# Weights of a 16-entry table: sixteen compares and multiply-adds against a binary tree on index bits

### Which function is being tuned?

```python
def _ghost_linear(x, idx, lut):
    w = lut[idx]                       # 16 float32 values, int32 indices 0..15
    return jnp.einsum('bsh,oh->bso', x, w)

xn = _layernorm(x)                     # x: 4 x 256 x 256, 1024 tokens of 256
s = _L0_attn_ref(xn, W_qkv, W_out)     # linear attention: phi, two running sums, a quotient
gate = _ghost_linear(xn, gate_idx, lut)    # gate_idx, up_idx: 688 x 256
up = _ghost_linear(xn, up_idx, lut)
g = _silu(_ghost_linear(_silu(gate) * up, down_idx, lut))   # down_idx: 256 x 688
x = x + s * g
...                                    # layer 1: attention and a top-6 mixture of 64 experts
```

### Which lines change?

Gate, up and the last two of the six column tiles of down are now looked up by a binary tree: a mask of the lowest index bit picks between two neighbouring values by AND and XOR (8 leaves), and 7 predicated copies, steered by the other three bits, merge them. TensorE's decode of the down table shrinks from 1536 to 1024 elements a partition, and of its sixteen sets of scaled identities ScalarE makes ten. The column tiles are now 128, 128, 128, 128, 112 and 64 wide; the last tile's gate and up share one matmul. The index tables of gate and up come interleaved by tile, the first expert weights are loaded after the look-up (its scratch lies in their place), and two down tiles of the second half move ahead of the first attention output.

```diff
-FT = -(-INTER // P)
+F_END = (P, 2 * P, 3 * P, 4 * P, INTER - P // 2, INTER)
+FT = len(F_END)
+BITS = 4
+BY_POOL = 6
-        CUT = [(0, 2 * P), (2 * P, 4 * P), (4 * P, INTER)]
+        CUT = [(0, 4 * P), (4 * P, 8 * P), (8 * P, 2 * INTER)]
-        WD_BANKS = FT * D // 512
+        WD_BANKS = 2
+        WD_F = WD_BANKS * 512 // D
...
+            sp.wait_ge(s_dec, len(CUT) + 1)
             for u in range(UNROLL):
                 load_weights(u, u)
...
-            for k in range(LUT):
+            pool.sem_inc(s_pieces)
+            for k in range(BY_POOL):
                 for i in range(PIECES):
                     ins = pool.tensor_scalar(diag[:, k, i], ident_b[:], lut_p[:, i, k:k + 1], None, ALU.mult)
                 ins.then_inc(s_diag, 1)
...
+            act.wait_ge(s_pieces, 1)
+            for k in range(BY_POOL, LUT):
+                for i in range(PIECES):
+                    ins = act.activation(diag[:, k, i], ident_b[:], ACT.Copy, scale=lut_p[:, i, k:k + 1])
+                ins.then_inc(s_diag_a, 1)
...
-                for g in range(2):
+                for first, last, bank in ((0, m, 0), (m, 2 * m, 1)) if f < FT - 1 else ((0, 2 * m, 0),):
                     for c in range(DC):
-                        mm = pe.matmul(ps[0:m, 2 * (j % 2) + g], wgu0[:, g, c, f * P:f * P + m],
+                        mm = pe.matmul(ps[0:last - first, 2 * (j % 2) + bank], wgu0[:, c, lo + first:lo + last],
                                        xT[:, c, half[hf]], start=c == 0, stop=c == DC - 1)
...
+            pe.wait_ge(s_h, len(GU) - 1)
+            downs(range(TH))
+            pe.wait_ge(s_h, len(GU))
+            downs(range(TH, TH + 2))
+            outs(0)
+            downs(range(TH + 2, NT))
+            if stage:
+                transposes(lambda t: rows[:, t, 0], s_xn1, range(TH))
+            outs(1)
...
-                    if k + 1 < LUT:
-                        dve.tensor_scalar(mask(k + 1), idx, float(k + 1), None, ALU.is_equal)
-                    ins = dve.scalar_tensor_tensor(acc, mask(k), lut[:, k:k + 1], acc, ALU.mult, ALU.add)
...
+                def leaf(b, i, ready=None):
+                    if ready is not None:
+                        dve.wait_ge(s_tree, base + ready)
+                    done(dve.tensor_scalar(value[b].bitcast(U32), low, lut_x[:, i:i + 1],
+                                           lut[:, 2 * i:2 * i + 1].bitcast(U32), ALU.bitwise_and, ALU.bitwise_xor))
+
+                def merge(b, i, c, ready, last=False):
+                    dve.wait_ge(s_tree, base + ready)
+                    done(dve.copy_predicated(value[b], bit[i], value[c]), last)
...
+                done(dve.tensor_scalar(low, bits, 31, 31, ALU.logical_shift_left, ALU.arith_shift_right))
+                for b in range(1, BITS):
+                    done(dve.tensor_scalar(buf(4 + b).bitcast(U32), bits, 1 << b, None, ALU.bitwise_and))
+                leaf(0, 0, 1)
...
+                merge(0, 3, 1, 18, last=True)
...
+            dve.wait_ge(s_gidx[0], 16)
+            look_up(*cut(0), {n: (mask_down,) for n in (13, 15, 17)})
+            dve.wait_ge(s_gidx[1], 16)
+            look_up(*cut(1), {n: (mask_down,) for n in range(4, 17)})
+            look_up(*cut(2), inner_at((9, 0), (15, 1)))
+            dve.wait_ge(s_drest, 32)
+            look_up(didx[:, WD_F:], wd0[:, WD_F:], inner_at((2, 2), (9, 3), (16, 4)))
```

More of the change, by code:

```diff
@@ L11 @@
+import functools
+import itertools
 from contextlib import ExitStack
@@ L20 @@
 U32 = mybir.dt.uint32
+U8 = mybir.dt.uint8
 ALU = mybir.AluOpType
@@ L39 @@
 PIECES = 3
-FT = -(-INTER // P)
+F_END = (P, 2 * P, 3 * P, 4 * P, INTER - P // 2, INTER)
+FT = len(F_END)
+BITS = 4
+BY_POOL = 6
+TREE_OPS = 18
+DMASKS = 3
 QKV_ORDER = [2, 3, 0, 1, 4, 5]
@@ L69, in fsize, with fstart, program @@
 def fsize(t):
-    return min(P, INTER - t * P)
+    return F_END[t] - (F_END[t - 1] if t else 0)
+def fstart(t):
+    return F_END[t] - fsize(t)
 def fssize(t):
     return min(P, FS - t * P)
-def program(nc, x_d, wqkv_d, wout_d, lut_d, gidx_d, uidx_d, didx_d, wq_d, wk_d, wv_d, wo_d,
+def program(nc, x_d, wqkv_d, wout_d, lut_d, guidx_d, didx_d, wq_d, wk_d, wv_d, wo_d,
             gate_d, wgu_d, wda_d, wdc_d, shg_d, shu_d, shd_d, out_d, stage=2):
@@ L96, in program @@
         R = sb("R", [P, 12900])
-        gu_idx = R[:, 0:2752].bitcast(I32).rearrange("p (g c o) -> p g c o", g=2, c=DC)
+        gu_idx = R[:, 0:2752].bitcast(I32).rearrange("p (c o) -> p c o", c=DC)
         didx = R[:, 2752:4288].bitcast(I32).rearrange("p (f o) -> p f o", f=FT)
[L99 to L103, removed]
+        bdidx = R[:, 4288:4800].bitcast(BF16)
+        dmask = R[:, 4800:4800 + DMASKS * 512].bitcast(BF16).rearrange("p (b n) -> p b n", b=DMASKS)
+        diag = R[:, 6336:6336 + LUT * PIECES * P // 2].bitcast(BF16).rearrange("p (k i m) -> p k i m", k=LUT, i=PIECES)
         rows = R[:, 0:NT * TOPK * ROW].rearrange("p (t k r) -> p t k r", t=NT, k=TOPK)
@@ L130, in program @@
         W = sb("W", [P, 4288])
-        wgu0 = W[:, 0:2752].rearrange("p (g c o) -> p g c o", g=2, c=DC)
+        wgu0 = W[:, 0:2752].rearrange("p (c o) -> p c o", c=DC)
         wd0 = W[:, 2752:4288].rearrange("p (f o) -> p f o", f=FT)
@@ L158, in program @@
         late = ring[:, :, :].rearrange("p u m -> p (u m)")[:, 0:NT * LATE * D].rearrange("p (t k d) -> p t k d", t=NT, k=LATE)
+        scratch = ring[:, :, :].rearrange("p u m -> p (u m)")[:, 0:8 * 8 * P].rearrange("p (b n) -> p b n", b=8)
         zeros = sb("zeros", [P, 2 * ROW])
@@ L185, in program @@
         lut_p = sb("lut_p", [P, PIECES, LUT])
+        lut_x = sb("lut_x", [P, LUT // 2], U32)
         lut_r = sb("lut_r", [P, 2, LUT])
@@ L194, in program @@
         s_lut = sem("s_lut")
-        s_gidx = [sem("s_gidx"), sem("s_uidx")]
+        s_gidx = [sem(f"s_gidx{n}") for n in range(2)]
+        s_drest = sem("s_drest")
+        s_tree = sem("s_tree")
         s_didx = sem("s_didx")
@@ L216, in program @@
         s_diag = sem("s_diag")
+        s_diag_a = sem("s_diag_a")
+        s_pieces = sem("s_pieces")
         s_dused = sem("s_dused")
@@ L283, in program @@
         out_t = out_d.rearrange("b (t p) d -> p (b t) d", p=P)
-        CUT = [(0, 2 * P), (2 * P, 4 * P), (4 * P, INTER)]
+        CUT = [(0, 4 * P), (4 * P, 8 * P), (8 * P, 2 * INTER)]
         GU = [(f, hf) for f in range(FT) for hf in range(NH)]
-        WD_BANKS = FT * D // 512
-        BETWEEN = [
[3 rows of a table removed]
-        ]
+        WD_BANKS = 2
+        WD_F = WD_BANKS * 512 // D
         half = [slice(hf * HALF, (hf + 1) * HALF) for hf in range(NH)]
@@ L340, in late_of, with up_of @@
             return u - (UNROLL - LATE_PAIRS) if last and u >= UNROLL - LATE_PAIRS else None
+        def up_of(f, j):
+            m = fsize(f)
+            return ps[0:m, 2 * (j % 2) + 1] if f < FT - 1 else ps[m:2 * m, 2 * (j % 2)]
         def slots_in(e, n):
@@ L375, in _ @@
                 sp.dma_start(x_sb[:, t:t + 2], x_t[:, t:t + 2]).then_inc(s_xin[t // 2], 16)
-            sp.dma_start(gu_idx[:, 0], gidx_d.rearrange("(c p) o -> p c o", p=P)).then_inc(s_gidx[0], 16)
+            guidx_c = guidx_d.rearrange("(c p) o -> p c o", p=P)
+            sp.dma_start(gu_idx[:, :, 0:CUT[0][1]], guidx_c[:, :, 0:CUT[0][1]]).then_inc(s_gidx[0], 16)
             sp.dma_start(wqkv, wqkv_d.rearrange("(c p) m -> p c m", p=P)).then_inc(s_wqkv, 16)
-            sp.dma_start(gu_idx[:, 1], uidx_d.rearrange("(c p) o -> p c o", p=P)).then_inc(s_gidx[1], 16)
-            sp.dma_start(didx[:, 0:FT - 1],
-                         didx_d[0:(FT - 1) * P].rearrange("(f p) o -> p f o", p=P)).then_inc(s_didx, 16)
+            sp.dma_start(didx[:, 0:FT - 2],
+                         didx_d[0:(FT - 2) * P].rearrange("(f p) o -> p f o", p=P)).then_inc(s_didx, 16)
+            sp.dma_start(gu_idx[:, :, CUT[0][1]:], guidx_c[:, :, CUT[0][1]:]).then_inc(s_gidx[1], 16)
             sp.wait_ge(s_pad, 1)
-            sp.dma_start(didx[0:fsize(FT - 1), FT - 1], didx_d[(FT - 1) * P:INTER]).then_inc(s_didx, 16)
+            for f in (FT - 2, FT - 1):
+                sp.dma_start(didx[0:fsize(f), f], didx_d[fstart(f):F_END[f]]).then_inc(s_drest, 16)
             sp.dma_start(wout[:], wout_d.rearrange("(c p) m -> p c m", p=P)).then_inc(s_wout, 16)
@@ L482, in _ @@
             pool.wait_ge(s_ident, 1)
-            pool.memset(didx[:, FT - 1], 0).then_inc(s_pad, 1)
+            pool.memset(didx[:, FT - 2:], 0).then_inc(s_pad, 1)
+            pool.wait_ge(s_pad, 1)
+            link(pool.memset(h0[fsize(FT - 1):, FT - 1], 0.0))
             link(pool.memset(keep, 1.0))
@@ L589, in _ @@
                 act.copy(xT[:, 1, half[hf]], ps[:, 2 * hf + 1]).then_inc(s_xTb, 1)
-            for lo, hi in CUT[1:]:
-                for g in range(2):
[L592 to L595, removed]
+            act.wait_ge(s_didx, 16)
+            act.copy(bdidx, didx[:, 0:WD_F].rearrange("p f o -> p (f o)")).then_inc(s_bidx, 1)
             for i in range(2 * DC * NH):
```

(102 more changed lines are left out.)

### Where does the old version spend its time?

How to read it: one execution, slowest core, us unless ns; L and a number is a source line. 1 busy time by engine, 2 the same in 40 slices (tenths; PEclk the granted TensorE clock), 3 DMA queues, 4 the chain that set the end, 5 groups by cost and what they waited for, 6 DMA issues and landing times.

```text
span 466.1 us, 9147 instructions
## 1 busy us (share of the span) xinstructions
PE 425.1 (91%) x2067; PEld 301.7 (65%) x2071; DVE 269.9 (58%) x692; ACT 146.7 (31%) x295; POOL 203.9 (44%) x213
## 2 busy tenths in 40 slices
PE   1999976899899989699979999999999999999794
PEld 1544322333477645445868888899889978898473
DVE  5999999999898697922102333333333333242356
ACT  1870012011113566321222443444334433443001
POOL 8999950001542207777731415351525343625200
PEclk9999999799999999899998999999999999999999
DMA  7999999950300202222234898899869987752994
GB/s 268 325 320 292 308 409 391 282 136 0 115 9 0 63 0 80 103 102 86 91 95 110 259 286 246 291 298 309 279 224 282 305 251 241 227 188 80 392 411 172
DMA packets 49644, 97.04 MB, mean 208 GB/s; under 512 B 6748, under 2 KB 24916, under 8 KB 49616
## 3 DMA queue, kind: packets, MB, share of 16 engines
q1 hardware_dynamic: 43616, 85.17, 57.8%
q0 software_dynamic: 5856, 11.54, 7.1%
q10 hardware_dynamic: 144, 0.01, 0.0%
HBM read 60.95 MB, written 39.93 MB: 216 GB/s over the span
## 4 chain that ended last, share of the span: by engine, by line
PE 52%; DVE 23%; POOL 9%; issue 8%; DMA 6%; ACT 1%; POOLq 1%; SPq 0%; ACTq 0%; DVEq 0%
PE ps L915 20%; DVE W L1025 10%; POOL slots L531 9%; PE ps L933 8%; PE ps L934 7%; PE ps L764 5%; PE ps L788 5%; PE ps L827 4%; DVE R L1024 3%; DMA ring<-late 2%; PE ps L798 2%; DMA late<-H,target 1%; DVE R L1004 1%; PE ps L728 1%; DMA x_sb<-in_x 1%
## 5 line engine op out<-in xcount | busy, mean ns | idle before, releaser
L546 POOL DMA_INDIRECT parts<-H,target x73 | 70.2, 962 | 118.4 <-ACT H L708 73.0
L915 PE MATMUL ps<-A,ring 128*112 128x128 f32 (+3 forms) x768 | 102.2, 290 | 1.4 <-issue 1.3
L915 PEld LDWEIGHTS ps<-A,ring 128*112 128x112 f32 (+1 forms) x768 | 97.3, 184 | 8.3 <-issue 7.2
L1267 DVE TENSOR_TENSOR H<-ps,L 64x128 f32<-64x128 f32 (+1 forms) x64 | 19.8, 309 | 113.8 <-ACT L L697 113.6
L531 POOL DMA_INDIRECT slots<-R,addr_u x48 | 48.0, 999 | 32.1 <-issue 32.1
L509 POOL TENSOR_SCALAR R<-ident_b,lut_p 128x128 bf16<-128x128 bf16 x48 | 56.8, 1200 | 0.1
L1025 DVE SCALAR_TENSOR_TENSOR W<-R,lut,W 128x1024 f32<-128x1024 bf16 (+1 forms) x45 | 53.6, 1192 | 0.0
L764 PE MATMUL ps<-xT,W 128*128 128x512 f32 (+1 forms) x96 | 45.3, 629 | 8.4 <-DVE H L993 6.8
L708 ACT ACTIVATE H<-ps,weight 128x256 f32<-128x256 f32 (+1 forms) x79 | 35.6, 470 | 54.8 <-PE ps L934 52.8
L933 PE MATMUL ps<-ring,L 112*128 112x256 f32 (+1 forms) x158 | 48.6, 389 | 0.2 <-DVE L L1270 0.2
L934 PE MATMUL ps<-ring,H 128*128 128x256 f32 (+1 forms) x158 | 47.1, 379 | 0.0
(11 more groups left out here) (165 smaller groups left out, 555.9 us busy)
## 6 DMA issues: line engine op xcount, KB each, us to landing
ring<-in_wgu SPq DMA_DIRECT2D x32, 704.0 KB, 4.7
slots<-zeros SPq DMA_DIRECT2D x1, 12384.0 KB, 51.6
A<-slots SPq DMA_DIRECT2D x64, 129.0 KB, 3.2
ring<-in_wda SPq DMA_DIRECT2D x32, 224.0 KB, 4.9
parts<-zeros SPq DMA_DIRECT2D x1, 6144.0 KB, 64.9
R<-parts SPq DMA_DIRECT2D x8, 768.0 KB, 12.1
late<-zeros SPq DMA_DIRECT2D x1, 4096.0 KB, 39.3
ring<-in_wdc SPq DMA_DIRECT2D x32, 128.0 KB, 5.1
```

What stands on the lines that cost most here:

```text
L546: pool.indirect_dma_start(out=out, in_=ye[0:m, u, e, j], out_offset=bass.IndirectOffsetOnAxis(ap=target[0:m, u, e, j:j + 1], axis=0), in_o ...
L915: mm = pe.matmul(out, rgu[u][:, e, c, lo:lo + m], xeT[:, b, e, c, 0:n], start=c == 0, stop=c == DC - 1)
```

### How long did it take before?

| what | value |
|---|---|
| median of 3 runs | 466.98 us (465.53 to 468.43) |
| profiled execution | 467.82 us, span 466.1 us |
| busy: PE, DVE, ACT, POOL | 425.1, 269.9, 146.7, 203.9 us |
| look-up on VectorE begins | 14.33 us |
| GpSimd's 48 scaled identities (L509) | 56.8 us |
| TensorE's last mask matmul ends, first gate matmul begins | 68.4 us, 69.94 us |
| granted TensorE clock, 14 to 77 us and 98 to 170 us | 1.00 |
| granted TensorE clock, 77.5 to 98.8 us | 0.84 |

### What happened to the run time?

Faster: a run takes 2.7% less time than it did.

The changed kernel takes 454.65 us (median of 4 runs, 453.99 to 456.28) against 466.75 us for the kernel before on the same chip: ratio 0.9732, 95% interval 0.969 to 0.9773, 12.1 us less. The profiled executions have spans of 452.3 us and 466.1 us, 13.8 us apart.

The account below looks back on a forecast made before the run. The prediction took VectorE to set the pace up to the first router logits. Look-up 13 us earlier, 2 us given back, sum 11 us less: 456 us, range 446 to 466.

Parts of the forecast that it names:

- Its main mechanism: VectorE's look-up, shortened by the trees, ends near 87.5 us instead of 100.3 us, 13 us earlier.
- the path from the look-up up to the logits: VectorE, after the look-up, carries phi, scans and quotients up to the first router logits at 157.1 us.
- The price of the tree: In VectorE's look-up, a tree of 1024 columns takes 18 us; four trees take 58 us in all.
- Its way to a slower kernel: Bitwise operations at the two-input rate: 25 us a tree, 81 us for all, about 475 us; slower by over 1%: 0.10.
- The length of the look-up: VectorE's look-up takes 73 us from 14.3 us, ending near 87.5 us.
- Waits for TensorE: In VectorE's look-up, waiting for TensorE adds perhaps 4 us.
- The instructions were put at 69 us: VectorE's look-up work: four trees at 58 us, plus 11 us for sixteen masks and five products.
- What ScalarE's identities are worth: ScalarE's sets keep GpSimd's 57 us of identities from holding the table back; needed, but no gain beside the look-up.
- What is given back: Behind the first attention output, the remaining half of down projection is too short to cover quotient and moments: 2 us lost.

### Why was the prediction right?

The forecast was 456 us with a range of 446 to 466 us, and the time is 454.65 us. Its main mechanism held: VectorE's look-up got shorter, and what was won there went on to the first router logits, 16.2 us of 17.7 us. One step of it was read wrongly: the forecast had VectorE carry the path from the look-up up to the logits at 157.1 us. In the kernel before, the chain of waits lies on TensorE for most of the stretch from 104.2 us on, first with 18 us of gate and up; in the changed kernel gate and up are done by 103.9 us. The gain went through because TensorE's work there starts behind a product of VectorE (at 103.5 us before, at 103.0 us after, where fewer steps are left to do).

**The main cause.** VectorE's look-up of the 16-entry table ended at 82.5 us instead of 100.2 us because the tree replaces compares and multiply-adds, and the identities made on ScalarE kept GpSimd from holding the tables back meanwhile. Both are needed. With the tree and everything else of the change, but all sixteen sets of identities back on GpSimd, the kernel took 467.81 us against 468.04 us for the kernel before (ratio 0.9992); with the identities on ScalarE alone, 468.88 us (1.0023); with both, 454.65 us (0.9732). With everything but the tree, compares and multiply-adds in its place, also for the third of the down table that moved to VectorE, it took 484.58 us, and the look-up ended 28.9 us later than with the tree.

**The price of the tree.** The forecast priced an operation on index bits like the kernel's one-input operations on 1024 four-byte elements, 0.68 to 0.76 us, and a predicated copy like a two-input one, 1.32 us. Measured: 0.69 to 0.71 us with constants, 0.82 us with per-partition scalars, 1.32 to 1.37 us. Its way to a slower kernel, bitwise operations at the two-input price with 475 us, did not come about (its own figures, 81 us of trees instead of 58 us, would have made 479 us). The Trainium skill, "VectorE: DVE Perf Modes", section "Mode 2×_2P", says that a one-tensor operation reads with both ports and does two elements a cycle even in fp32; this trace agrees for shifts, AND and XOR on uint32 too (0.69 to 0.82 us, not 1.3 us, for 1024 columns).

**The length of the look-up.** Forecast 73 us, measured 67.7 us (14.9 to 82.5 us). Waits for TensorE were put at 4 us; VectorE stood still for 1.5 us. The instructions were put at 69 us as a sum of mean durations; measured, their durations add up to 73 us, but neighbours overlap, and the engine was busy for 66.2 us.

**What ScalarE's identities are worth.** The forecast called them needed, but no gain beside it. The first half is shown by the 467.81 us above: TensorE then waits 10.7 us for GpSimd. The second half is not quite right. Put into the kernel before, they make it 0.6% faster (464.05 us against 466.87 us, ratio 0.9941) once 30 one-element instructions bring GpSimd's program back to its old length: VectorE's look-up ends 3.2 us earlier. In its second piece the multiply-add takes 1278 ns instead of 1364 ns and the compare 424 ns instead of 495 ns. Without the filling the look-up ends 2.2 us earlier, and the scatter loses this again.

**What is given back.** The forecast was 2 us, for the half of the down projection that is left behind the first attention output and is too short to cover quotient and moments. That term was right in size and place: 1.5 us were lost between the end of the look-up and the first logits (58.3 us instead of 56.8 us), where TensorE stands still for 2.9 us and then, in the second attention output, has a mean granted clock of 0.67 for 5.2 us. With the old order put back this stretch took 56.5 us, but the kernel took 454.74 us, the same as with the new order, so the order brings the whole time nothing either way. A second loss was not foreseen: 2.2 us between the slot addresses and the first scatter, after GpSimd's program had become 30 instructions shorter. Adding 30 one-element instructions took that gap away again, and the kernel took 452.4 us. By the times alone those 2 us are not clear of noise; in the other pair, 468.88 us without the filling (ratio 1.0023) and 464.05 us with it (0.9941), the gain is clear of it.

So the forecast of the end was close in part by luck, because two errors offset each other: the look-up ended 5 us earlier than forecast, and more than the forecast 2 us were lost behind it (3.9 us in the two profiled executions, which end 13.8 us apart; 5.6 us by the medians, which lie 12.1 us apart).

Left open: what the gate and up matmuls saved in the last column tile (88 instead of 96) are worth by themselves; whether the third of the down table had to move to VectorE, since no run has the tree with TensorE's table at its old size; and why filling up GpSimd's program recovered about 2 us in the changed kernel and nearly 4 us (ratio 1.0023 to 0.9941) in the other pair. The profiles go part of the way: the first scatter came 1.7 us earlier in the one and 3.4 us in the other, because the addresses before it came 0.4 us later and 1.05 us earlier; why these moved is not known.

### What carries over to other kernels?

When one engine leads and a second is close behind, price the change for both: here the tree without the other engine's relief and the relief without the tree each left the time as it was, and together they brought 2.7%. Sum durations per instruction as an upper bound and check them against the busy time of the stretch, because neighbours overlap. After a change of the number of instructions on an engine, look at its first instruction after a long wait: a gap that the profile calls issue, with a packet of the instruction queue in it, came and went here with the number of instructions in front and not with the work behind it.

### What did the runs show of the hardware?

**Instruction loading on the path.** In the changed kernel GpSimd's gap between the slot addresses (157.85 us) and its first scatter (161.24 us) holds one packet, on an instruction queue. The DMA view, 158.5 to 161.1 us:

```profile
DMA packets 1, 0.01 MB, mean 3 GB/s; under 512 B 0, under 2 KB 0, under 8 KB 0
## 3 DMA queue, kind: packets, MB, share of 16 engines
q14 instruction: 1, 0.01, 1.2%
```

With 30 instructions more in front the gap is 1.23 us instead of 3.39 us, in a second pair of kernels 1.23 us instead of 3.60 us, and it holds no such packet. The Trainium skill, "Advanced Engine Details and Errata", section "ISA Cache", says that an engine's instruction cache has only two lines, of 256 instructions each. No run here shows the size or the number of lines; that the gap follows the number of instructions in front fits it.

**VectorE beside GpSimd.** In the second piece of the look-up in the kernel before, while GpSimd multiplied identities, a compare on 1024 columns took 495 ns and a multiply-add 1364 ns. In the same kernel with ten of the sixteen sets made by ScalarE, so that GpSimd was idle there, they took 422 and 1280 ns; with GpSimd's one-element multiplications beside part of the piece, 424 and 1278 ns. The multiply-add is not slowed by every such neighbour: in the first piece of the kernel before, 15 to 28 us, it took 1272 ns beside the identities too; what makes the difference is not shown. The other way round, GpSimd's identities took between 0.6 and 4.3 us each (median 1.2 us) in the run where it made all 48 beside the tree. The Trainium skill, "Advanced Engine Details and Errata", section "Mode Summary", says that VectorE's second port is shared with GpSimd, and that GpSimd's instructions and VectorE's two-port instructions block each other. The rows of the compares, which read one tensor, agree (495 and 422 ns).

**Predicated copy.** With a mask read as every fourth byte of a 32-bit tile, a predicated copy costs about as much as a two-input operation: 1374 ns for 1024 columns and 732 ns for 512, where the multiply-add took 1316 and 746 ns.
